# Twelve pairs of filling matmuls taken out of the row maxima of attention

## What was changed

Behind each of the first twelve units of sequence 0 TensorE issued two filling matmuls into `ps_c`; they are no longer issued. Nothing else is moved, and no result depends on them.

```diff
                 pe.wait_ge(v_kept, 4)
                 for u in range(12):
                     maxima(0, u, u + 1)
-                    keep_warm(2, ps_c)
                 turn_max(0, 0)
                 maxima(0, 12, 13)
                 turn_qk(1, 0)
```

## The computation

```python
# x: (16, 256, 288); 16 heads of 18; every norm is over the last axis, eps 1e-6
mod = swish(c) @ w_mod + b_mod
sh_msa, sc_msa, g_msa, sh_mlp, sc_mlp, g_mlp = split(mod, 6)
xn = ln(x) * (1 + sc_msa) + sh_msa
q, k, v = heads(xn @ w_qkv + b_qkv)
q, k = ln(q) * g_q, ln(k) * g_k
attn = softmax(q @ k.T * 18 ** -0.5)
x = x + g_msa * (heads_back(attn @ v) @ w_proj + b_proj)
xn2 = ln(x) * (1 + sc_mlp) + sh_mlp
x = x + g_mlp * (gelu(xn2 @ w1 + b1) @ w2 + b2)
```

## The kernel as it stood

| | before |
|---|---|
| time, median of 3 runs | 137.71 us (136.04 to 137.97) |
| span of the profiled execution, slowest core (core 3) | 134.6 us |
| spans of the 8 cores in it | 131.7 to 134.6 us |
| TensorE busy | 117.9 us, 88% of the span |
| VectorE busy | 80.2 us, 60% |
| ScalarE busy | 73.9 us, 55% |
| GpSimd busy | 51.1 us, 38% |
| the chain that ended last, TensorE's share | 78% |
| mean granted TensorE clock, core 3 | 0.958 |
| from the first unit of maxima of sequence 0 to the first scores | 46.6 to 63.5 us |

### One profiled run, no edit

The page is one execution under the profiler, slowest core; times in us unless marked ns, Lnnn a source line. Parts: engine busy times, 40 slices in busy tenths (PEclk is TensorE's granted clock), DMA queues, the critical chain, the costliest instruction groups (busy, mean ns, idle before and its releaser), DMA issues.

```text
span 134.4 us, 3131 instructions; the slowest of 8 cores (131.7 to 134.6 us)
## 1 busy us (share of the span) xinstructions
PE 118.6 (88%) x1004; PEld 95.7 (71%) x1004; DVE 79.0 (59%) x195; ACT 73.7 (55%) x125; POOL 51.3 (38%) x77
## 2 busy tenths in 40 slices
PE   2906998984999999999799999999699999999990
PEld 2906897973989876667344475458689999999980
DVE  2156399879886788968799743654533564320023
ACT  2201193068069893836988478678490575545520
POOL 4035347110408004889999300020052372334420
PEclk9995589999689999999999999999999999999998
DMA  2799999002992600000000000000000000020002
GB/s 14 167 226 290 248 220 209 29 0 26 379 278 75 174 1 7 0 0 2 6 1 0 2 7 0 5 0 0 2 2 5 0 0 0 5 88 0 0 0 88
DMA packets 5324, 8.59 MB, mean 64 GB/s; under 512 B 1167, under 2 KB 3515, under 8 KB 5310
## 3 DMA queue, kind: packets, MB, share of 16 engines
q1 hardware_dynamic: 4868, 8.38, 24.0%
q10 hardware_dynamic: 442, 0.03, 0.3%
HBM read 7.79 MB, written 0.59 MB: 62 GB/s over the span
## 4 chain that ended last, share of the span: by engine, by line
PE 73%; DMA 7%; DVE 7%; issue 6%; ACT 4%; DVEq 1%; SPq 1%; ACTq 0%
DMA wm<-in_L_cond_w_mod 7%; PE ps_a L409 6%; PE ps_c L284 4%; PE ps_a L284 4%; PE ps_a L463 3%; PE ps_d L463 3%; PE ps_b L284 3%; PE ps_b L533 2%; PE ps_d L533 2%; PE ps_d L540 2%; PE ps_b L449 2%; PE ps_d L511 2%; PE ps_b L534 2%; PE ps_b L540 2%; PE ps_c L333 2%
## 5 line engine op out<-in xcount | busy, mean ns | idle before, releaser
L966 DVE TENSOR_REDUCE neg_max<-ps_a 128x2 f32<-128x512 f32 x32 | 21.3, 688 | 4.7 <-PE ps_a L409 3.7
L1151 POOL TENSOR_TENSOR g_lo<-squares,g_hi 128x256 fp32r<-128x256 f32 x17 | 12.8, 754 | 21.5 <-ACT g_hi L750 21.1
L284 PE MATMUL ps_b<-ident 128*128 128x128 f32 x100 | 16.4, 327 | 2.4 <-POOL ident L1161 2.4
L284 PEld LDWEIGHTS ps_b<-ident 128*128 128x128 f32 x100 | 15.1, 237 | 3.3 <-issue 3.2
L1128 POOL TENSOR_TENSOR rstd<-var_eps,neg_half 128x2 f32<-128x2 f32 x4 | 2.8, 692 | 27.5 <-DVE var_eps L859 27.5
L1154 POOL TENSOR_TENSOR w_lo<-w_raw,w_hi 128x288 fp32r<-128x288 f32 (+1 forms) x15 | 12.7, 886 | 0.4 <-POOL wp_c L1205 0.2
L409 PE MATMUL ps_a<-kT,qT 54*128 54x256 f16 x64 | 11.8, 272 | 0.5 <-DVE neg_max L966 0.5
L726 ACT ACTIVATE probs<-ps_b,score_scale 128x1024 f32<-128x1024 f32 x8 | 8.9, 1114 | 2.5 <-PE ps_b L449 2.2
L726 ACT ACTIVATE probs<-ps_c,score_scale 128x1024 f32<-128x1024 f32 x8 | 8.9, 1110 | 1.4 <-PE ps_c L449 1.4
L284 PE MATMUL ps_c<-ident 128*128 128x128 f32 x48 | 8.5, 300 | 0.0
L750 ACT ACTIVATE g_hi<-squares 128x256 fp32r<-128x256 f32 x18 | 7.5, 418 | 1.6
(11 more groups left out here) (242 smaller groups left out, 327.5 us busy)
## 6 DMA issues: line engine op xcount, KB each, us to landing
wm<-in_L_cond_w_mod SPq DMA_DIRECT2D x1, 1296.0 KB, 14.4
w_raw<-in_L_cond_w SPq DMA_DIRECT2D x1, 1296.0 KB, 10.9
w_raw<-in_L_cond_w SPq DMA_DIRECT2D x1, 1152.0 KB, 5.5
wq_raw<-in_L_cond_w_qkv SPq DMA_DIRECT2D x3, 288.0 KB, 8.0
wm<-in_L_cond_w_mod SPq DMA_DIRECT2D x1, 648.0 KB
res<-in_x SPq DMA_DIRECT2D x2, 288.0 KB, 7.5
gates<-gates_scratch SPq DMA_DIRECT2D x2, 288.0 KB, 4.0
out_x<-gated SPq DMA_DIRECT2D x4, 144.0 KB, 1.9
```

Source lines behind the costliest of these rows:

```text
L284: pe.matmul(dst[:, 0:P], ident[:, :], ident[:, :], start=True, stop=True)
L966: dve.tensor_reduce(neg_max[s][:, quad // 2, qt, parity, j:j + 2], ps_a[:, BANK * parity:BANK * (parity + 1)].rearrange("p (j n) -> p j n" ...
L1151: pool.tensor_tensor(g_lo[s][:, m, :], g_full[:, n % G_BUFS, :], g_hi[s][:, m, :].bitcast(F32), ALU.subtract).then_inc(g_lo_kept, 1)
```

## Timing with the edit

The kernel now needs 2.4% more time.

The changed kernel took 139.91 us (median of 4 runs, 139.31 to 140.47), the kernel before 137.84 us beside it (median of 4). The medians differ by 2.1 us. The ratio, with a 95% interval, is 1.0242 (1.0168 to 1.0316), so the change made the kernel slower, and whether by more than 2% stays open. The ratios in this document leave out executions in which the cores of one die ran longer at a lower clock, so they can differ from the ratio of the two medians.

What follows compares the result with a forecast made beforehand. TensorE was taken to set the pace at 0.96 us a unit, VectorE a close second. Savings of 0.6, 0.3 and 1.0 to 1.4 us gave some 135.7 us; with the clock risk named, the forecast was 136.1 us, range 134.6 to 139.0.

Steps and rivals of the forecast that it cites:

- VectorE is a close second in the units, at some 0.83 to 0.85 us each: First six units: VectorE could start the next maximum some 0.83 us after this one's; TensorE took 0.96 us a unit.
- The sum: Units up to the turn of the first maxima: 0.6, 0.3 and 1.0 to 1.4 us, about 2.0 us less.
- The turn of the first maxima comes some 2 us earlier: Behind the units: normalisation of q for sequence 1 starts 0.9 us earlier, and another 1.0 to 1.4 us up to the turn.
- Behind it TensorE is dense again and carries the gain: Behind the turn of the first maxima: TensorE is dense and keeps the gain of about 2.0 us.
- The clock may fall, at nearly even odds, at a cost of 2 to 3.5 us: Dense transposes and scores behind the units: 4 to 7 us run at half speed, costing 2 to 3.5 us; nearly even odds.
- With the fall, 138 to 139 us: Whole kernel, if the clock falls in the units: 138 to 139 us, no faster than before; nearly even odds.

## Looking back

### Why the prediction was wrong

The prediction gave 136.1 us, with 134.6 to 139.0 as its range, and the kernel took 139.91 us where the kernel before took 137.84 us. The main cause of the slowdown is not in it. VectorE writes the row maxima as two float16 parts (the split, two short instructions), and TensorE waits for them. **On seven of the eight cores the second of these instructions, on 16 columns and on the path, was held by GpSimd's low-part subtractions and took 2.1 to 2.5 us instead of 0.4 us; TensorE idled 1.8 to 2.1 us for it and then ran for 3.4 to 6.8 us at 1.2 GHz.** On the eighth core the split ahead of it was held 2.1 us. With nothing else changed but GpSimd made to wait at two places, so that the split took 0.17 us, the changed kernel took 137.53 us beside 136.84 us of the kernel before, and its cores' mean length from the first unit to the end fell from 90.6 us to 87.6 us, which is that of the kernel before (87.7 us).

- *VectorE is a close second in the units, at some 0.83 to 0.85 us each.* Right in kind, and the gain was larger: a unit without fillers took 0.73 us. The sum added the whole 0.22 us of the Newton step to the 0.60 us ahead of it; the next maximum starts 0.13 us after the step's start (50.60 and 50.73 us), before the step's recorded end.
- *The turn of the first maxima comes some 2 us earlier.* Right: 9.4 us after the first unit instead of 11.8 us.
- *Behind it TensorE is dense again and carries the gain.* This step failed. TensorE was dense, but for most of that stretch at 1.2 GHz, on all 8 cores: 7.5 us in the mean from that turn to the first scores instead of 5.0 us, with 1.82 instead of 1.00 us for each turn of q and k. The stretch from the first unit to the scores took 16.9 us, before 16.8 us. With three fillers for two units, and GpSimd made to wait at three places, the clock stayed at 1.00 and the stretch took 15.7 us: there, the part of the gain that was left in reached the scores.
- *The clock may fall, at nearly even odds, at a cost of 2 to 3.5 us.* The size was right (2.5 us), and it fell in every core. The odds rested on one core of the kernel before; the other seven had a gap of 1.7 to 1.9 us at the same place and kept the clock at 1.00, so that row could not settle them. The Trainium skill, in "TensorE: Matmul & The Clock Gate", section "What's actually happening", says that the gate is set by how busy the engine has recently been. The traces agree: with two fillers behind each unit the clock stayed at 1.00, and without them it fell to 0.50, on core 1 with no gap in TensorE's work over 1 us.
- *With the fall, 138 to 139 us.* This step failed too, and it set the upper end of the range. The fall by itself took back the 2.5 us that the units won and made no more of it, as the run with GpSimd's two waits shows. What came on top of it has no term in the sum: a split that GpSimd holds. The kernel before showed that its time depends on GpSimd, 0.37 to 0.45 us at two places and 0.17 us where GpSimd was idle. The Trainium skill, in "GPSIMD Engine Reference", section "Specifications", says that GpSimd shares its SBUF interfaces with VectorE, with contention for VectorE instructions that have two inputs in SBUF. The split's second step has two such inputs, and the traces agree: 0.17 us with GpSimd waiting, 2.16 us against its run of subtractions, while the first step, with one input, took 0.16 us beside the same run.
- The late hold was shown to be on the path by putting a delay there into the kernel before, with all its fillers: VectorE's step 3.1 us later, the stretch 4.0 us longer, the clock down to 0.50 behind it on all 8 cores, 142.06 us beside 137.32 us.

What stays open: a stretch of units without fillers and with the clock at 1.00 was not measured, as the bare stretch is what lets it fall. Why the split is held in one case and not in another was not tried either. GpSimd's series comes 1.3 us earlier after the first unit than in the kernel before, but the split met it in both kernels, and how far a subtraction had run when the split began does not decide it alone: in the kernel before with the delay added, it began 0.16 us after the start of one on core 1 and on core 6, and took 1.42 and 0.66 us.

### What to carry to other kernels

Filling matmuls are paid for where they pace the path and earn their cost in the dense work behind them: before taking them out, count what that work costs at 1.2 GHz (here 2.5 us, as much as the fillers cost). Take out in small steps, with the clock row beside each: here 18 fillers for 24, with three waits of GpSimd added, made the kernel 0.6% faster (0.1 to 1.1%), and 12 or none, without such waits, made it 3.0% and 2.4% slower. A short VectorE instruction on the path whose time varies with what GpSimd does (0.17 us alone, 0.4 us beside it) is a risk to any change that moves one against the other; a wait that keeps GpSimd's background work off it cost little (ratio 1.006, 1.001 to 1.011, in the kernel before) and removed a 2 us hold.

### What was not expected of the hardware

- The busy time of TensorE in the profile's windows did not tell whether the clock would hold. Over the first 8.4 us of the units on core 1, one filler a unit gave 7.97 us busy and the clock then fell to 0.50; three for two units gave 7.94 us busy and the clock stayed at 1.00.
- Behind a gap of TensorE of 1.8 us the clock fell in a dense stretch, and on core 1 it stayed at 0.50 for 6.4 us of unbroken work. A gap of that length does not always bring a fall: in the kernel before every core has one of 1.7 to 1.9 us that starts between 30 and 34 us, and only core 2's clock fell behind it.
- A VectorE instruction that takes 0.17 us alone took 2.16 us beside GpSimd's subtractions of 0.77 us in a row and ended with the last of them. Beside a single subtraction of 2.6 us it took 2.09 us, and 2.40 to 2.49 us on six cores with one filler a unit.
